# A two-layer decoder on eight cores: block inverse by columns for two pairs at once, decay rows by DMA, paired cross attention, reassociated retention

## The chip, the cores and the metric

The kernel runs on the 8 cores of one Trainium2 chip. The same program runs on each; core c owns 64 of the 512 positions of each of the 4 sequences, and computes what those need. The metric is the device time of the slowest core in microseconds. The engines are TensorE (PE), VectorE (DVE), ScalarE (ACT), GpSimd (POOL) and SyncE (SP), which here only issues DMAs. A matmul of float32 operands shows as two records in the trace.

## The reference

The input x is (4, 512, 512). Six blocks follow one another, each as x = layernorm(x + block(x)):

```python
# layer 0
Q, K = relu(x Wq' + bq) * decay, relu(x Wk' + bk) * decay      # 16 heads of 32
out  = (Q KV) / (Q . Ksum + eps)                                # KV = sum K V, Ksum = sum K
qk   = x_g' ctx_g / 8;  ret = softmax(qk) applied to ctx_g      # 8 groups of 64 rows of each sequence
h    = ternary feed-forward with quantised inputs               # 512 -> 2816 -> 512
# layer 1
q, k, v = silu(conv4(x W_qkv)); q, k = l2norm(q)/sqrt(128), l2norm(k)   # 16 heads of 128
step:  S = S exp(g_t); delta = (v_t - k_t S) b_t; S += k_t delta; o_t = q_t S
o    = rmsnorm(o silu(x W_z)) W_out
Q, K, V = x Wh, ctx Wh, ctx Wh (4 heads of 128)                 # retention
A    = max(|sum over batch of Q K' * D|, 1);  Y = groupnorm(A V);  relu(x wg) * Y wo
gene feed-forward: top 32 of 1024 logits, softmax, gather, tanh gate
```

## The kernel before, in words

`decoder` calls the stages in order; the tokens stay on chip in `x_tok` (16 tiles of 128 rows).

`linear_attention` runs over 4 batch rows. TensorE makes q, k, v (L147, L171, L181), then `kv` from k_tok and v_tok (L191) and `ksum` from k_tok and a square of ones (L196); VectorE masks both with C_HEADS (L307), and q is multiplied with both.

`cross_attention` runs over 32 units: 16 tiles t with two groups g of 64 rows. For a unit TensorE makes four score banks with the rows of the group as contraction (L445), VectorE takes maxima (L588), ScalarE exponentials with their sums (L512), VectorE and GpSimd each scale half of `probs` by the inverse sums (L602, L429), TensorE transposes them (L459) into two banks, VectorE and ScalarE copy these, and TensorE mixes (L470) 128 rows of context, of which VectorE adds the 64 that belong to the group (L616). Between these, ScalarE and VectorE make the ternary weights of the next stage (`weight_sum`, `clip_weights`, `ternary`).

`ternary_ffn` is not touched.

`delta_attention` treats 16 heads by 4 sequences, two sequences (s = 0, 1) at a time: 32 pairs. It is a pipeline written out by hand: in iteration `it`, each engine's program interleaves pair a = it (projection and convolution), t = it-1 (norms, transposes, the gram of the keys), n = it-2 (the inverse of a unit triangular matrix of 128x128 for each of 4 chunks, and the decays) and r = it-3 (the scan over 4 chunks: weigh, rest, grow, state, recall, rhs). So the order in each queue is fixed. The pieces that the change touches:
- keys are transposed to tokens (`turn_k`, L1371), squared and summed (L1670), normalised by VectorE (`normalise`, L1948, L1951), transposed back (`turn_kn`, L1387), and their gram (L1403) times beta is `n_t` (L1958);
- the inverse: SyncE writes n_t to DRAM, reads its 16x16 diagonal blocks into 64 partitions, GpSimd solves them row by row in 15 steps of two operations (`solve`, L1860, L1864), SyncE writes them back to DRAM and reads whole matrices as `u`. TensorE transposes u (`turn_u`, L1429), and `off_left` and `off_both` double the block size at levels 4, 5 and 6 (L1439, L1455, L1458; L1445, L1465, L1469), VectorE writes the results (`double`). For level 4 GpSimd prepares a masked copy (L1844);
- the decays: GpSimd multiplies a mask with g_log (L1837), TensorE sums it and adds the causal mask (`decays`, L1418, L1419), ScalarE takes exp (L1690), and VectorE multiplies it into u;
- `own_queries`, `own_gates` make q and the gate z of the core's own rows, once a head; `outputs` (L1510, L1512) makes the own rows of the result, s on its own half of the rows.

`delta_outputs` normalises, transposes and multiplies with w_out. `retention` loads its tables at its start; for each of 4 heads it projects the context to keys (L2266) and values (L2273), copies them out, makes scores (L2282), applies the mask, absolute value and maximum on VectorE, and multiplies with the values (L2290). Then gates, normalisation and the output projection. `gene_ffn` is not touched.

Of the kernel before, what the change touches and what calls it, by code (L numbers as in the profile page):

```python
# [36 lines left out]
FIRST_LEVEL, LEVELS = 4, 7  # L37
(C_IDENT, C_AFTER, C_UPTO, C_NOTYET, C_HEADS, C_ONES) = range(6)
C_LEVEL = 6
N_SQUARES = C_LEVEL + 1  # L40
# [39 lines left out]
def linear_attention(nc, A, x_tok, squares, columns, psum):  # L80
# [7 lines left out]
    with ExitStack() as ctx:  # L88
# [9 lines left out]
        k_lin, k_tok, v_tok = (sb(n, [P, TPB, D]) for n in ("k_lin", "k_tok", "v_tok"))  # L98
# [14 lines left out]
        pe_did = Steps(sem("pe_did"), each("q", KT)[1:] + each("k", TPB) + each("v", TPB) + ["kv", "ksum"]  # L113
                       + each("ratio", KT) + each("y", TPB))
        act_did = Steps(sem("act_did"), each("q_relu", KT)[1:] + each("k_relu", TPB) + each("z_eps", KT) + each("std", TPB))
        pool_did = Steps(sem("pool_did"), each("q_decay", KT) + each("x_bias", TPB))
        dve_did = Steps(sem("dve_did"), each("k_lin", TPB) + each("v_lin", TPB) + ["kv", "ksum"]
# [23 lines left out]
        def _(pe):  # L141
# [16 lines left out]
            for b in range(0, B):  # L158
# [29 lines left out]
                pe.wait_ge(*dve_did.now(b, f"v_lin{TPB - 1}"))  # L188
                for j in range(KT):
                    for c in range(TPB):  # L190
                        mm = pe.matmul(psum[4][:, j * P:(j + 1) * P], k_tok[:, c, j * P:(j + 1) * P],  # L191
                                       v_tok[:, c, j * P:(j + 1) * P], start=c == 0, stop=c == TPB - 1)
                mm.then_inc(*pe_did.step("kv"))
                for j in range(KT):
                    for c in range(TPB):
                        mm = pe.matmul(psum[5][:, j * P:(j + 1) * P], k_tok[:, c, j * P:(j + 1) * P],  # L196
                                       squares[:, C_ONES, :], start=c == 0, stop=c == TPB - 1)
                mm.then_inc(*pe_did.step("ksum"))
# [8 lines left out]
                pe.wait_ge(*dve_did.now(b, "ksum"))  # L207
# [64 lines left out]
        def _(pool):  # L272
            pool.sem_inc(*pool_did.start())
# [15 lines left out]
        def _(dve):  # L289
            dve.sem_inc(*dve_did.start())  # L290
            dve.wait_ge(rows_in, 96)
            for b in range(0, B):
# [5 lines left out]
                for j in range(TPB):  # L298
                    dve.wait_ge(*pe_did.now(b, f"v{j}"))
                    dve.tensor_tensor(v_tok[:, j, :], psum[j][:, :], b_v[:, :], ALU.add) \  # L300
                        .then_inc(*dve_did.step(f"v_lin{j}"))
# [3 lines left out]
                for name, dst, bank in (("kv", kv, 4), ("ksum", ksum, 5)):  # L305
                    dve.wait_ge(*pe_did.now(b, name))
                    dve.tensor_tensor(dst[:, :, :], psum[bank][:, :].rearrange("p (j e) -> p j e", e=P),  # L307
                                      squares[:, C_HEADS, :].unsqueeze(1).to_broadcast([P, KT, P]), ALU.mult) \
                        .then_inc(*dve_did.step(name))
# [32 lines left out]
def cross_attention(nc, A, x_tok, squares, columns, psum, raw, raw_in, w_tern, w_mean, inv_rms):  # L342
# [11 lines left out]
    with ExitStack() as ctx:  # L354
# [4 lines left out]
        probs, probs_t = sb("probs", [P, G, KT, D]), sb("probs_t", [P, G, KT, D])  # L359
        neg_max, total, inverse = (sb(n, [P, G, KT]) for n in ("neg_max", "total", "inverse"))  # L360
        stats, moments, squared = sb("stats", [P, 6]), sb("moments", [P, 2]), sb("squared", [P, TILES // 4, D])
        all_moments, std, rstd = sb("all_moments", [P, TILES, 2]), sb("std", [P, TILES]), sb("rstd", [P, TILES])
        ident = squares[:, C_IDENT, :]
        groups = [(g, j) for g in range(G) for j in range(KT)]
# [5 lines left out]
        scored = Steps(sem("scored"), [f"score{g}{j}" for g, j in groups])  # L370
        expo_did = Steps(sem("expo_did"), [f"exp{g}{j}" for g, j in groups])
        max_did = Steps(sem("max_did"), [f"max{g}{j}" for g, j in groups])
        pe_did = Steps(sem("pe_did"), each("mix", G))
# [25 lines left out]
        def has(u):  # L399
            return 0 <= u < TILES * G  # L400
# [32 lines left out]
        def _(pe):  # L433
            for e in (scored, pe_did):
                pe.sem_inc(*e.start())
# [2348 lines left out]
```

## Time and profile before

| what | us |
|---|---|
| median of 3 runs | 2732.18 (2725.05 to 2732.96) |
| span of the profiled execution, slowest core (core 1) | 2722.6 |
| spans of the eight cores | 2690.4 to 2722.6 |
| PE busy | 2324.0 (85%) |
| DVE busy | 1485.0 (55%) |
| ACT busy | 1181.9 (43%) |
| POOL busy | 755.0 (28%) |

The profile is of one execution, and the durations in this document come from it. Its span runs from the first to the last instruction of a core; the time of a run contains a little more. Busy is the time in which at least one instruction of the engine was under way. A granted clock of 1.00 is 2.4 GHz and 0.50 is 1.2 GHz. In the timeline the start of one line to the start of the next is what a group of instructions occupies, its duration also contains the pipeline's depth.

### The profile page before, as it was taken

What the parts mean: (1) busy time and instruction counts of PE and PEld (TensorE: products, weight loads), DVE (VectorE), ACT (ScalarE), POOL (GpSimd) and SP (SyncE); (2) the same over time, 40 slices, a digit from 0 to 9 for tenths busy, and PEclk for the clock granted to TensorE, in tenths of its full rate; (3) what the DMA queues carried; (4) which work ended last, traced back from release to release, by engine and by line L of the source; (5) the groups of instructions that cost most, each with busy time, mean ns of one, the idle gap of its engine ahead of it and who ended that gap; (6) DMA issues with size and microseconds to landing.
All of it is one profiled execution on the core that took longest, in us unless ns stands there. A gap on an engine that the chain in (4) does not pass through costs nothing. (4 is left out here: it accounts for less than half of the span.)

```text
span 2722.6 us, 47541 instructions; the slowest of 8 cores (2690.4 to 2722.6 us)
## 1 busy us (share of the span) xinstructions
PE 2324.0 (85%) x14218; PEld 1522.1 (56%) x14218; DVE 1485.0 (55%) x3061; ACT 1181.9 (43%) x2625; POOL 755.0 (28%) x1354
## 2 busy tenths in 40 slices
PE   7999799997566578999999999989999999986884
PEld 3444344443333255666667666767666766676462
DVE  0444566886577643555555555555555555543125
ACT  1111154564566524454545455555555554532111
POOL 1111022221456602233333324242424232321000
PEclk9999778998778778999999999999999999975887
DMA  6000130000000010111111111111111111112400
GB/s 192 2 14 0 41 122 24 32 24 27 1 1 1 1 50 18 43 43 27 43 43 43 30 49 38 48 44 28 43 43 43 28 43 43 28 27 71 130 26 8
DMA packets 160807, 106.16 MB, mean 39 GB/s; under 512 B 74288, under 2 KB 141488, under 8 KB 157232
## 3 DMA queue, kind: packets, MB, share of 16 engines
q1 hardware_dynamic: 158832, 93.41, 11.9%
q10 hardware_dynamic: 1728, 9.71, 1.2%
q8 instruction: 124, 2.03, 0.3%
q14 instruction: 123, 1.01, 0.1%
HBM read 82.65 MB, written 19.92 MB: 38 GB/s over the span
## 5 line engine op out<-in xcount | busy, mean ns | idle before, releaser
L1358 PE MATMUL bank<-da_x_t,da_weights 128*128 128x512 f32 x1024 | 531.8, 617 | 13.0 <-DVE da_conv_q L2001 9.7
L1860 POOL TENSOR_TENSOR da_outer_product<-da_blocks_in,da_blocks_inv 64x15 f32<-64x15 f32 (+7 forms) x480 | 134.2, 280 | 771.4 <-DMA da_blocks_in<-da_grams 706.0
L1931 DVE SCALAR_TENSOR_TENSOR da_conv<-bank,da_taps,da_conv 128x511 f32<-128x511 f32 (+2 forms) x384 | 286.1, 745 | 45.7 <-ACT da_conv L1655 17.4
L1358 PEld LDWEIGHTS bank<-da_x_t,da_weights 128*128 128x128 f32 x1024 | 167.9, 196 | 68.5 <-issue 66.0
L1938 DVE SCALAR_TENSOR_TENSOR da_kv<-da_kv,da_conv 128x512 f32<-128x512 f32 x128 | 100.3, 784 | 159.4 <-ACT da_kv L1662 159.4
L1864 POOL TENSOR_TENSOR da_blocks_inv<-da_blocks_inv,da_outer_product 64x15 f32<-64x15 f32 (+7 forms) x480 | 141.0, 294 | 70.2 <-POOL da_outer_product L1860 2.3
L1662 ACT ACTIVATE da_kv<-da_conv 128x512 f32<-128x512 f32 x128 | 80.7, 630 | 171.3 <-DVE da_conv L1931 169.9
L445 PE MATMUL bank<-xa_ctx_tok,xa_x_scaled 64*128 64x512 f32 x256 | 134.4, 678 | 10.7 <-DMA xa_ctx_tok<-ctx_dram 10.7
L821 PE MATMUL bank<-w_tern,tf_xq_t 128*128 128x352 bf16 x512 | 104.5, 364 | 38.2 <-DVE tf_h L1007 37.8
L429 POOL TENSOR_TENSOR xa_probs<-xa_probs,xa_inverse 128x512 f32<-128x512 f32 x64 | 67.1, 1069 | 243.8 <-DVE xa_inverse L597 243.8
L470 PE MATMUL bank<-xa_probs_t,xa_ctx_t 128*128 128x512 f32 x256 | 130.1, 635 | 0.9 <-DVE xa_w_scale L632 0.9
L512 ACT ACTIVATE xa_probs<-bank,xa_neg_max 128x512 f32<-128x512 f32 x128 | 86.8, 686 | 97.9 <-DVE xa_neg_max L588 97.1
L1496 PE MATMUL bank<-da_rest,da_kn 128*128 128x128 f32 x384 | 67.3, 298 | 56.5 <-ACT da_rest L1714 56.0
L1837 POOL TENSOR_TENSOR da_gm<-squares,da_g_log 128x512 f32<-128x512 f32 x64 | 67.2, 1052 | 163.4 <-PE bank L1419 115.3
L1496 PEld LDWEIGHTS bank<-da_rest,da_kn 128*128 128x128 f32 x384 | 56.8, 199 | 95.4 <-issue 95.3
L445 PEld LDWEIGHTS bank<-xa_ctx_tok,xa_x_scaled 64*128 64x128 f32 x256 | 50.7, 209 | 90.8 <-issue 90.8
L821 PEld LDWEIGHTS bank<-w_tern,tf_xq_t 128*128 128x128 bf16 x512 | 53.5, 110 | 84.9 <-issue 52.9
L1704 ACT ACTIVATE da_y<-bank 32x128 f32<-32x128 f32 x128 | 34.4, 269 | 152.7 <-PE bank L1445 151.1
L1655 ACT ACTIVATE da_conv<-bank,da_taps 128x512 f32<-128x512 f32 x128 | 88.0, 688 | 26.0 <-PE bank L1358 26.0
L588 DVE TENSOR_REDUCE xa_neg_max<-bank 128x1 f32<-128x512 f32 x128 | 83.3, 685 | 26.4 <-PE bank L445 25.2
L459 PEld LDWEIGHTS bank<-squares,xa_probs 128*128 128x128 f32 x512 | 61.7, 150 | 63.3 <-issue 63.1
L1662 ACT ACT_TABLE_LOAD x62 | 79.5, 1283 | 39.4 <-DVE da_conv L1931 38.9
(349 smaller groups left out, 5265.3 us busy)
## 6 DMA issues: line engine op xcount, KB each, us to landing
da_weights<-qkvz_dram SPq DMA_DIRECT2D x16, 1024.0 KB, 6.3
da_grams<-da_n_t SPq DMA_DIRECT2D x32, 512.0 KB, 3.2
da_u<-da_inverses SPq DMA_DIRECT2D x32, 512.0 KB, 4.0
raw<-gate_t_dram ACTq DMA_DIRECT2D x4, 1408.0 KB, 16.0
la_x_t<-x_t_dram SPq DMA_DIRECT2D x4, 1024.0 KB, 10.2
x_tok<-x_dram SPq DMA_DIRECT2D x1, 4096.0 KB, 29.8
xa_ctx_tok<-ctx_dram SPq DMA_DIRECT2D x16, 256.0 KB, 2.9
xa_ctx_t<-ctx_tiles_dram SPq DMA_DIRECT2D x16, 256.0 KB, 2.6
```

Source lines behind the costliest of these rows:

```text
L445: pe.matmul(psum[j][:, :], x_scaled[t % 2][64 * g:64 * g + 64, j * P:(j + 1) * P], ctx_tok[t % 2][64 * g:64 * g + 64, :], start=True, stop ...
L470: mm = pe.matmul(psum[6 + g][:, :], ctx_t[t % 2][:, n * P:(n + 1) * P], probs_t[:, g, n, :], start=n == 0, stop=n == KT - 1)
L512: act.activation(probs[:, g, j, :], psum[j][:, :], ACT.Exp, bias=neg_max[:, g, j:j + 1], accum_out=total[:, g, j:j + 1]).then_inc(*expo_di ...
L821: mm = pe.matmul(psum[k % 2 * 2 + up][:, 0:CHUNK], xq_t[s][:, c, :], gate_w(c, up, k), start=c == 0, stop=c == KT - 1)
L1358: mm = pe.matmul((k_bank, v_bank)[n][:, :], weights[h % 2][:, c, K + n, :], x_t[:, c, b, :], start=c == 0, stop=c == KT - 1)
L1496: pe.matmul(first[s], kn[s][i % DEEP][:, c, :], rest[s][:, :], start=True, stop=True) \
L1655: act.activation(conv[s][:, n, :], (k_bank, v_bank)[n][:, :], ACT.Copy, scale=taps[:, h, (K + n) * TAPS + 3:(K + n) * TAPS + 4]).then_inc( ...
L1662: act.activation(kv[s][:, n, :], conv[s][:, n, :], ACT.Tanh, scale=0.5) \
L1860: pool.tensor_tensor(product, blocks_in[:, 0:j, j:j + 1].to_broadcast(shape), blocks_inv[:, j:j + 1, j:Z0].to_broadcast(shape), ALU.mult) \
L1864: pool.tensor_tensor(blocks_inv[:, 0:j, j:Z0], blocks_inv[:, 0:j, j:Z0], product, ALU.subtract) \
L1931: dve.scalar_tensor_tensor(conv[s][:, n, k:SEQ], (k_bank, v_bank)[n][:, 0:SEQ - k], taps[:, h, (K + n) * TAPS + 3 - k:(K + n) * TAPS + 4 - k],
L1938: dve.scalar_tensor_tensor(kv[s][:, n, :], kv[s][:, n, :], 1.0, conv[s][:, n, :], ALU.add, ALU.mult) \
```

## The change

It changes six things; the stages' order stays.

1. Linear attention: v_tok gets a 129th column of ones per block, so that one group of matmuls gives kv and ksum; the result lies in two banks, and VectorE masks it in four pieces.
2. Cross attention works on whole tiles: scores of both groups in turns, probabilities unscaled, the mix of each group into its own 64 rows of one bank, and the inverse sums spread over the rows by small matmuls (`spread_inverse`); VectorE multiplies once, GpSimd adds to x_tok.
3. Delta attention, inverse: blocks of 32x32 (FIRST_LEVEL 5), solved by columns for both pairs of a head together on 128 partitions in 31 steps; level 4, `turn_u` and the masked copy are gone. VectorE transposes the blocks in 32x32 squares (`turned_inverse`). The pipeline is one iteration deeper before the inverse (n = it-3, r = it-4).
4. Decays: the sums are written to DRAM once as rows; for each pair SyncE broadcasts 8 rows to all partitions, GpSimd subtracts the column and takes the minimum with 0, ScalarE takes exp.
5. Raw keys: they are not normalised. Their inverse square sums go into beta and the gains (`scales`), the square root into v.
6. Retention is reassociated (q times Wh', scores with the raw context, the context mixed before Wh), and its tables are loaded from the start of `delta_outputs`.

The core of the diff, new lines:

```diff
@@ cross_attention, tensor
+                for g in range(G):
+                    rows = slice(64 * g, 64 * g + 64)
+                    mm = pe.matmul(score_bank(j, g)[:, :], x_scaled[t % 2][rows, j * P:(j + 1) * P],
+                                   ctx_tok[t % 2][rows, :], start=True, stop=True)
...
+                for g in range(G):
+                    mm = pe.matmul(mix_bank[64 * g:64 * g + 64, :], ctx_t[t % 2][:, n * P + 64 * g:n * P + 64 * g + 64],
+                                   probs_t[:, g, n, :], start=n == 0, stop=n == KT - 1)
@@ delta_attention, sync
+                for it in range(PAIRS + 2):
+                    if it % 2 == 0 and 2 <= it // 2 + 1 < H:
+                        weights_of(it // 2 + 1)
+                    if it % 2 == 1 and has(it - 3):
+                        inverses_of(it // 2 - 1)
+                        inverse_of(it - 3)
+                    if has(it - 2):
+                        rows_of(it - 2)
+                    if has(it):
+                        grams_of(it)
+                    if it % 2 == 1 and has(it):
+                        blocks_of(it // 2)
+                    if it % 2 == 1 and has(it - 2):
+                        inverse_of(it - 2)
@@ delta_attention, gpsimd
+                def decays(i):
...
+                        for c in range(C):
+                            did = pool.tensor_scalar(diff[i % 2][:, s, c, :], diff[i % 2][:, s, c, :], chunk_of(i, s, c, cum), 0.0,
+                                                     ALU.subtract, ALU.min)
+                    for j in range(Z0 - 1):
+                        m, after = j // 2 + 1, slice(j + 1, Z0)
+                        shape = [2 * BLOCKS, m, Z0 - 1 - j]
...
+                        pool.tensor_tensor(product, blocks_inv[:, 0:m, j:j + 1].to_broadcast(shape),
+                                           blocks_in[:, j:j + 1, after].to_broadcast(shape), ALU.mult) \
...
+                        pool.tensor_tensor(blocks_inv[:, 0:m, after], blocks_inv[:, 0:m, after], product, ALU.subtract) \
...
+                        if j == DECAYS_AT:
+                            decays(2 * h)
+                for h in range(H):
+                    solve(h)
+                    for i in (2 * h - 3, 2 * h - 2):
+                        if has(i):
+                            gated_output(i)
+                    decays(2 * h + 1)
@@ delta_attention, vector
+                def turned_inverse(i):
+                    u = u_both[i % 2]
+                    dve.wait_ge(u_in[i % 2], 16 * NB * (i // 2 + 1))
...
+                    for n in range(NB - 1):
+                        some, cols = slice(n * Z0, (n + 1) * Z0), slice(n % 2 * Z0, n % 2 * Z0 + Z0)
+                        did = dve.transpose(t_[some, :, :, cols].rearrange("p s c n -> p (s c) n"),
+                                            u[some, :, :, some].rearrange("p s c n -> p (s c) n"))
...
+                    scan(r, carry, 0)
+                    if has(a):
+                        conv_taps(a, 0, 0, "k")
+                    scan(r, remain, 1)
+                    if has(a):
+                        silu(a, 0, 0, "k")
+                        conv_taps(a, 1, 0, "k")
+                    scan(r, carry, 1)
+                    if has(n):
+                        turned_inverse(n)
+                    scan(r, remain, 2)
+                    if has(a):
+                        silu(a, 1, 0, "k")
+                        scaled_gram(a, 0)
+                    scan(r, carry, 2)
+                    scan(n, double5)
+                    scan(r, remain, 3)
+                    if has(a):
+                        conv_taps(a, 0, 1, "v")
+                    scan(n, decayed_left)
+                    if has(a):
+                        scaled_gram(a, 1)
@@ retention, tensor
+            scores(0)
+            for h in range(H):
+                if h + 1 < H:
+                    scores(h + 1)
+                mix(h)
+                if h:
+                    out(h - 1)
+            gates()
+            out(H - 1)
```

## Rows read from the trace of the kernel before

**Rows 1.** Windows of core 1 by stage: busy us of each engine, clock, DMA share, GB/s
```profile
18.60:319.00 300.40, 283.27 (x832) 139.12 (x832) 127.76 (x148) 39.19 (x65) 40.51 (x32) 0.99 0.12 37
319.00:664.00 345.00, 325.54 (x1036) 159.10 (x1036) 256.77 (x498) 176.90 (x376) 85.63 (x80) 0.89 0.16 50
...
985.00:1110.00 125.00, 107.90 (x568) 74.59 (x569) 51.82 (x93) 46.03 (x102) 19.95 (x55) 0.86 0.07 19
1110.00:2397.00 1287.00, 1189.74 (x9552) 875.25 (x9550) 734.63 (x1645) 672.85 (x1683) 417.82 (x1058) 0.98 0.14 40
2397.00:2508.00 111.00, 85.21 (x580) 75.84 (x577) 33.15 (x94) 31.40 (x82) 26.95 (x73) 0.63 0.19 55
2508.00:2555.00 47.00, 34.60 (x96) 18.68 (x96) 15.62 (x30) 7.17 (x14) 0.00 (x0) 0.86 0.00 1
2555.00:2661.00 106.00, 84.99 (x472) 63.02 (x472) 28.11 (x53) 17.30 (x33) 0.00 (x0) 0.84 0.33 100
```

**Rows 2.** Groups by line: busy us, mean ns, idle before; the ksum matmuls
```profile
L196 PE MATMUL bank<-squares,la_k_tok 128*128 128x128 f32 x128 | 14.9, 275 | 0.0
```

**Rows 3.** Timeline of PE in a steady iteration: start us, duration us
```profile
1803.06 1.06 PE L1458 MATMUL bank<-da_u,da_y 128*128 128x64 f32 x8
1803.95 0.66 PE L1502 MATMUL bank<-da_state,da_kn_t 128*128 128x128 f32 x4
...
1809.75 0.45 PE L1510 MATMUL bank<-da_delta,da_p_t 128*64 128x128 f32 x4
1810.02 0.39 PE L1512 MATMUL bank<-da_state,da_q_own 128*64 128x128 f32 x4
1810.35 2.07 PE L1519 MATMUL bank<-da_x_t,da_weights 128*128 128x268 f32 x8
...
1819.75 0.60 PE L1371 MATMUL bank<-squares,da_kv 128*128 128x128 f32 x4
1820.19 1.95 PE L1529 MATMUL bank<-da_weights,da_x_t_own 128*128 128x128 f32 x16
...
1833.29 0.39 PE L1418 MATMUL bank<-squares,da_gm 128*128 128x128 f32 x2
...
1834.56 0.66 PE L1490 MATMUL bank<-da_rhs,da_u 128*128 128x128 f32 x4
```

**Rows 4.** Timeline of PE in cross attention, full clock
```profile
549.47 3.70 PE L445 MATMUL bank<-xa_ctx_tok,xa_x_scaled 64*128 64x512 f32 x8
553.10 1.09 PE L459 MATMUL bank<-squares,xa_probs 128*128 128x128 f32 x8
```

**Rows 5.** Groups by line: VectorE's half of the scaling of probs
```profile
L602 DVE TENSOR_SCALAR xa_probs<-xa_probs,xa_inverse 128x512 f32<-128x512 f32 x64 | 57.7, 941 | 0.4 <-DVE xa_inverse L597 0.3
```

**Rows 6.** Groups by line in the steady stretch 1110 to 2397
```profile
L1439 PE MATMUL bank<-da_t,da_level 128*128 128x64 f32 x464 | 55.1, 272 | 0.0
...
L1951 DVE TENSOR_TENSOR da_kn<-bank,da_inv 128x512 f32<-128x512 f32 x58 | 40.1, 692 | 10.6 <-DVE da_inv L1948 10.1 <-PE bank L1496 0.5
```

**Rows 7.** Timeline of POOL in one solve, small and large steps
```profile
1816.15 0.22 POOL L1860 TENSOR_TENSOR da_outer_product<-da_blocks_in,da_blocks_inv 64x15 f32<-64x15 f32 x1 [22.87 <-DMA da_blocks_in<-da_grams]
1816.51 0.23 POOL L1864 TENSOR_TENSOR da_blocks_inv<-da_blocks_inv,da_outer_product 64x15 f32<-64x15 f32 x1
...
1822.56 0.31 POOL L1864 TENSOR_TENSOR da_blocks_inv<-da_blocks_inv,da_outer_product 64x64 f32<-64x64 f32 x1
1823.01 0.30 POOL L1860 TENSOR_TENSOR da_outer_product<-da_blocks_in,da_blocks_inv 64x63 f32<-64x63 f32 x1
```

**Rows 8.** Groups by line: a TENSOR_SCALAR on POOL
```profile
L772 POOL TENSOR_SCALAR tf_xn<-tf_xn 128x512 f32<-128x512 f32 x16 | 31.2, 1950 | 68.3 <-ACT tf_xn L878 68.3
```

**Rows 9.** The page's DMA issues: KB each, us from issue to landing
```profile
da_grams<-da_n_t SPq DMA_DIRECT2D x32, 512.0 KB, 3.2
da_u<-da_inverses SPq DMA_DIRECT2D x32, 512.0 KB, 4.0
```

**Rows 10.** Timeline of PE in retention
```profile
2570.82 4.02 PE L2273 MATMUL bank<-rt_w_h,rt_ctx_t 128*128 128x128 f32 x32
```

More of the change, by code:

```diff
@@ L188, in _ @@
                 pe.wait_ge(*dve_did.now(b, f"v_lin{TPB - 1}"))
+                pe.wait_ge(*pool_first.now(0, "ones"))
                 for j in range(KT):
                     for c in range(TPB):
[L191 to L198, printed above, removed]
+                        mm = pe.matmul(psum[4 + j // 2][:, j % 2 * (P + 1):(j % 2 + 1) * (P + 1)], k_tok[:, c, j * P:(j + 1) * P],
+                                       v_tok[:, c, j, :], start=c == 0, stop=c == TPB - 1)
+                    if j % 2:
+                        mm.then_inc(*pe_did.step(f"kv{j // 2}"))
                 def ratio(j):
@@ new lines, in turn @@
+            def turn(t, n):
+                if n == 0:
+                    pe.wait_ge(*expo_did.now(t, f"exp{KT - 1}{G - 1}"))
+                for g in range(G):
+                    pe.wait_ge(*(copied[g].now(t, f"copy{n - 1}") if n else copied[g].before(t, f"copy{KT - 1}")))
+                    for j in range(KT):
+                        mm = pe.transpose(turn_bank[g][:, j * P:(j + 1) * P], probs[t % 2][:, g, j, n * P:(n + 1) * P], ident)
+                    mm.then_inc(*pe_turn.step(f"turn{n}{g}"))
@@ new lines, in mix, with spread_inverse @@
+                mm.then_inc(*pe_mix.step(f"mix{n}"))
+            def spread_inverse(t):
+                pe.wait_ge(*inverse_did.now(t, "did"))
+                pe.wait_ge(*mixed_did.before(t, "did"))
+                for j in range(KT):
+                    for g in range(G):
+                        mm = pe.matmul(spread_bank[64 * g:64 * g + 64, j * P:(j + 1) * P],
+                                       inverse[t % 2][:, j, g:g + 1].to_broadcast([P, 64]), ident, start=True, stop=True)
+                mm.then_inc(*pe_mix.step("spread"))
@@ L526, in weight_sum, with copy @@
+            def copy(t, n):
+                act.wait_ge(*pe_mix.before(t, f"mix{n}"))
+                act.wait_ge(*pe_turn.now(t, f"turn{n}1"))
+                act.activation(probs_t[:, 1, n, :], turn_bank[1][:, :], ACT.Copy).then_inc(*copied[1].step(f"copy{n}"))
             def weight_sum(n):
@@ new lines, in inverses, with copy @@
+            def inverses(t):
+                dve.wait_ge(*expo_did.now(t, f"exp{KT - 1}{G - 1}"))
+                dve.wait_ge(*pe_mix.before(t - 1, "spread"))
+                dve.reciprocal(inverse[t % 2][:, :, :], total[t % 2][:, :, :]).then_inc(*inverse_did.step("did"))
+            def copy(t, n):
+                dve.wait_ge(*pe_mix.before(t, f"mix{n}"))
+                dve.wait_ge(*pe_turn.now(t, f"turn{n}0"))
+                dve.tensor_copy(probs_t[:, 0, n, :], turn_bank[0][:, :]).then_inc(*copied[0].step(f"copy{n}"))
@@ L1241, in own_rows, with keys, inverse, d_t @@
                 return slice(s * OWN, (s + 1) * OWN)
+            def keys(i, s, c):
+                return k_feat[i % KEYS][:, s, c * P:(c + 1) * P]
+            def inverse(i, s):
+                return u_both[i % 2][:, s]
+            def d_t(i, s):
+                return diff[i % 2][:, s]
+            def n_t(i, s):
+                return n_both[i % GRAMS][:, s]
+            def gain(i, s, c, which):
+                return scales[:, i % SCALES, s, which, c:c + 1]
             @block.sync
@@ L2390, in _ @@
-            dve.wait_ge(rest_in, 64)
-            dve.wait_ge(*pe_head.now(H - 1, "out"))
+                    .then_inc(*dve_attn.step("attn"))
+            dve.wait_ge(held.rest_in, 64)
+            dve.wait_ge(*pe_out.now(H - 1, "did"))
             def norm_of(k, src, names):
```

1727 lines of the change are left out of this document (832 added, 895 removed).

## The prediction

> **What bounds the kernel now.** I read the stage table first [rows 1]: one line for each stretch between two changes of code, with each engine's busy time. Five of the seven stretches are TensorE's. In linear attention it is busy 283 of 300 us, in cross attention 326 of 345, and in the steady part of delta attention 1189.7 of 1287. That steady part is 29 pipeline iterations of 44.4 us: TensorE 41.0, VectorE 734.6/29 = 25.3, ScalarE 23.2, GpSimd 14.4. So all others have room, and 3.4 us an iteration are TensorE's waits. The fill (125 us for three iterations), the drain (111 us, clock 0.63) and retention (106 us) are chains. The profiled execution spans 2722.6 us; the median of the runs is 2732.2, so about 9.6 us lie around the span or between executions, and I add them at the end.
>
> **Linear attention.** The 16 matmuls a batch row for ksum become a 129th column of v: their group goes [rows 2], 14.9 us in four batch rows, on the path, as TensorE never waits there. The 129th column costs under 1%. VectorE masks in four pieces of half the width, and two of them start while TensorE is on the second half; it ends about 0.2 us later than now per batch row. Sum: -13 us (bounds -15 and -8).
>
> **Cross attention.** Now 345 us for 16 tiles, 21.6 each. What changes for TensorE: scores of the two groups (rows 0 to 63 and 64 to 127) are issued in turns into two banks, and the mix writes 64 rows per group instead of 128 of which half are thrown away. Count and length stay, 16 matmuls of 512 columns a tile, in pairs on different halves of the array. Do such pairs run at once? In [rows 3] eight records of `outputs` (128x64 weights, 128 columns, the two batches on different halves of the output rows) take 1809.75 to 1810.35, 0.60 us; eight full-width ones of only 64 columns take 0.89 (1803.06 to 1803.95). So column halves overlap. For row halves no row exists: they cost between half and all of it; I take half, as the nearest row is the column pair. Scores are 3.63 us for four now [rows 4], so the 16 matmuls come to 7.3 us a tile in place of 14.5. 32 transposes stay: 8 x 0.44 = 3.5 (1819.75 to 1820.19) [rows 3]. The new `spread_inverse` is eight small matmuls, 0.9 (paired) to 1.8. TensorE: 11.7 us a tile.
>
> The Trainium skill (TensorEngine Tiling (Array Packing), Key Properties) says that changing the tiling mode drains TensorE; by that rule the new order, with some ten changes a tile, would pay for each. Here the 0.60 us above contain the change into and out of 64-column tiles, so the trace does not show a price that matters.
>
> VectorE: 256.8 us in the stretch [rows 1] less 57.7 for scaling probs [rows 5] less 15 (an estimate: small operations of 0.13 us, 16 stay of 128) for the reciprocals; the copy and product at 128x512 that replace the two adds cost the same. 184/16 = 11.5 us a tile. ScalarE keeps its work, 176.9/16 = 11.1. GpSimd loses the scaling and gets one add. Three engines at 11.1 to 11.7 with PSUM banks handed round cannot all be full: I add 20% for interlock, 14.1 us a tile, and weight clipping at the end of six tiles is inside that mean. 16 x 14.1 = 226, plus the first wait and cold start (the clock is 0.89 over the stretch) and the last tile's chain, 24. Total 250: -95 us. Bounds: 230 (-115), and 345 if row and column pairs both run one after the other (0).
>
> **Delta attention, work.** Removed from TensorE per iteration, start to start [rows 3]: the decay sums, 2 x 1.27 (1833.29 to 1834.56); level 4 of the doubling, four runs of 0.89 = 3.6, and its left product, whose 464 records are the same number as each of these runs' [rows 6], 1.8; the transposes of u and of kn, 4 x 0.44 = 1.8. 41.0 - 2.5 - 3.6 - 1.8 - 1.8 = 31.3 us. With today's 3.4 us of waits that is 34.7. VectorE loses the normalised keys (40.1 us in 29 iterations, 1.4 [rows 6]) and four level-4 adds of half its width (1.7, an estimate from that row), and gets six small operations for the scales with waits on itself (1.5) and three 32x32 transposes of 256 columns. These have no row: between 0.2 (a small operation) and 0.7 us (the full-width row of [rows 6]) each, I take 0.4. It stays near 25. ScalarE exchanges two table loads against scaled copies of v and stays near 22.
>
> **Delta attention, the inverse.** The block solve grows from 16x16 to 32x32 and runs once for two pairs. Its latency now lies in a loop: n_t of pair 2h+3 is made, in VectorE's order, behind `turned_inverse(2h)`, and the next `turned_inverse` (two iterations on) waits for the solve that starts from that n_t. One step of the solve now is 0.36 us for 15 elements and 0.45 for 63, start to start [rows 7]: 0.333 us plus 1.84 ns an element. After the change: 31 columns, 62 operations, 2 x 2856 elements: 20.6 + 10.5 = 31 us, 32 with the wider operand. Inside it stands `decays(2h)`: eight TENSOR_SCALAR of 128 columns. The one row of that kind is 1.95 us for 512 [rows 8]: a quarter is 0.49, with a fixed 0.2 it is 0.69; I take 0.67 plus the two small adds, 6.5 us (bounds 4.3 and 9). Four transfers: grams (four issues, 3.2 us landing), blocks (3), inverses (3), u (four issues, 4.0) [rows 9] (those are of 512 KB pieces; the new ones are smaller, in packets of 128 bytes): with issues 4.8, 4.0, 4.0, 5.5. Loop latency 32 + 6.5 + 18.3 = 57 us. From `turned_inverse` to the next second n_t VectorE does half of its iteration, 13 us. The loop takes 70 us for two iterations, 35 each.
>
> So two bounds fall together, 34.7 by TensorE's work and 35 by the loop. Where TensorE stands in the loop's stall its clock falls, as in the drain; I take 36 us. What is late next if either goes is the other. `decays(2h+1)` after the solve waits for its rows behind `inverses_of` on SyncE's queue, about 10 us; it is hidden by the 31 us until the next blocks land. The row transfers (512 KB a pair, the size of the grams now) lie beside all that.
>
> The Trainium skill (SBUF - State Buffer) says that a VectorE operation with two SBUF inputs and a GpSimd operation that reads SBUF hold each other off. By that rule the denser VectorE would stretch the solve; by row 1823.01 behind 1822.56 [rows 7] the spacing is 0.45 with VectorE half busy. It enters as the slow case below.
>
> **Delta attention, sum.** Gates and decay sums are now ahead of the loop, 18 us. Four fill iterations without scan or doubling, about 23 us (an estimate: just over half of a steady one); the first solve delays the fourth: 132 us to iteration 4. Then 28 x 36 = 1008. Drain: the last solve's 57 us less the 11 already run, then the rest of that iteration and two more of scan chain at low clock, 50: 96 us. 1236 against 125 + 1287 + 111 = 1523: -287.
>
> **The end.** `delta_outputs` loses two reductions of 128x2048 and an operation on the last pair: -4 of 47 us (four times the 0.69 us of [rows 6] for each reduction would be 5). Its SyncE queue now loads retention's tables under those 43 us, where TensorE is 35 us busy, so they are hidden; were the first pieces late, head 0 would wait some landings of the size of [rows 9], 4 to 10 us. Retention drops k and v projections and their copies: per head four matmul groups of about 4 us [rows 10] (one of 3.7 for the keys) become two and a small one, and `scores(h+1)` covers the attn chain. 17 us a head become 8.5: -34; the back projection and `out(3)` behind the gates give back 7. -27 us (bounds -15, -35).
>
> Sum: -13 - 95 - 287 - 4 - 27 = -426. 2722.6 - 426 + 9.6 = 2306 us.
>
> **Rivals.** (a) The loop is shorter than I think, or its stall is absorbed, and interlock alone decides at 33 us: 28 x 3 = -84, 2222. For it: transfers are smaller than their rows. Chance 17%. (b) The tile pairs do not overlap with fp32 and 512 columns: TensorE stays at 19 us a tile, cross attention near 345: 2400. Against it is the column pair in [rows 3]; nothing speaks on row pairs. 12%. (c) The loop is longer, 82 us, because GpSimd's steps at 128 partitions or beside a fuller VectorE cost 0.6 us, or since TensorE's interlock is 20%: 41 us an iteration, 2306 + 140 = 2446. 20%. (d) Slower than before: the solve decides everything. The gain of 426 us is used up at 36 + 436/28 = 51.6 us an iteration, a loop of 103 us, a solve of 65: from about 1.0 us per step instead of 0.50. The place is GpSimd's columns; every row of the solve speaks against it. 3%. (e) The forecast's own case: 47%. The last 1% is no change, by several halves at once.
>
> **How the numbers follow.** The forecast is the likeliest case. A range of 8 in 10 reaches from past (a) (iterations of 31 to 32 us) to (c): 2170 to 2450. A measurement tells 0.3%, 8 us, from no change: faster 0.96, same 0.01, slower 0.03.
>
> **What would show it.** Steady iterations of 70 to 74 us a pair, VectorE idle before the transpose of u on a DMA every second iteration, TensorE 31 us busy in each. The solve: 38 us from the first column to the last with eight scalar operations inside. Cross attention near 250 us with scores in 3.7 us per four pairs of groups. If iterations all have equal length and no DMA wait stands before the transposes, the loop was not the bound. If scores of a tile take 7 us, pairing failed.

## The result and the profile after

| | us |
|---|---|
| before, median of 4 runs | 2732.57 |
| after, median of 4 runs | 2541.33 (2539.34 to 2557.66) |
| ratio | 0.931 (95% interval 0.925 to 0.937) |
| forecast | 2306 (2170 to 2450) |
| span of the profiled execution, slowest core (core 5) | 2539.1 |

The kernel is 7% faster, and 235 us slower than forecast. In some executions a half of the chip runs at a lower clock and the time is some per cent longer; the single times and the narrow ranges below are of the other executions.

Each core's span and clock (two of eight). Before, all cores lay within 1.2%.

```profile
core 5: 2539.1 us, clock 0.862
...
core 7: 2378.4 us, clock 0.874
```

That is the first surprise: 160 us between cores that do the same work. In the next execution cores 2 and 3 were the slow ones (2538 and 2528), cores 0 and 1 took 2418 and 2398: slow cores come in neighbouring pairs, and not always the same.

The stages of core 5, columns as in [rows 1]. The lines are linear attention, cross attention, then delta attention's fill, its 28 steady iterations and its drain, `delta_outputs`, retention:

```profile
17.80:307.00 289.20, 270.66 (x704) 125.50 (x704) 128.24 (x155) 39.29 (x65) 40.31 (x32) 0.98 0.12 38
307.00:588.00 281.00, 229.47 (x1292) 109.42 (x1292) 187.65 (x325) 177.11 (x377) 36.32 (x32) 0.91 0.19 62
912.00:1055.40 143.40, 97.67 (x465) 56.66 (x464) 66.39 (x126) 63.47 (x166) 38.05 (x89) 0.83 0.20 32
1055.40:2260.70 1205.30, 931.84 (x6984) 630.73 (x6982) 678.84 (x1592) 564.50 (x1616) 531.20 (x1212) 0.88 0.32 40
2260.70:2366.00 105.30, 75.22 (x565) 63.15 (x564) 39.29 (x114) 27.28 (x83) 38.75 (x93) 0.54 0.31 61
2366.00:2409.00 43.00, 33.55 (x96) 17.00 (x96) 11.36 (x28) 8.03 (x16) 0.00 (x0) 0.89 0.97 281
2409.00:2477.00 68.00, 55.58 (x336) 43.99 (x336) 18.62 (x39) 8.51 (x17) 0.00 (x0) 0.90 0.14 43
```

Cross attention takes 281 us and not 250, and delta attention's fill and drain are each about 10 us over their forecast. But most of the miss is in the steady part. There, 28 iterations take 43.0 us each (forecast 36), and TensorE is busy 33.3 of them at a clock of 0.88. On core 7 the same stretch:

```profile
1062.90:2094.80 1031.90, 897.77 (x6984) 606.36 (x6982) 679.50 (x1593) 562.71 (x1616) 539.05 (x1212) 0.94 0.30 46
```

36.9 us each. So the question is what core 5 waits for and core 7 less. Its page, DMA issues, and GpSimd's timeline in one solve (start, duration):

```profile
da_diff<-da_decay_sums SPq DMA_DIRECT2D x32, 512.0 KB, 24.3
```

```profile
1260.75 0.42 POOL L1877 TENSOR_TENSOR da_blocks_inv<-da_blocks_inv,da_outer_product 128x121 f32<-128x121 f32 x1
1267.38 3.00 POOL L1848 TENSOR_SCALAR da_diff<-da_diff,da_cum 128x128 f32<-128x128 f32 x4 [6.22 <-DMA da_diff<-da_decay_sums]
```

The decay rows of a pair, 512 KB, land 24.3 us after their issue; the median landing of the pipeline's other transfers is 2 to 7 us. On the cores of this execution the median landing in the delta stage is 21.6 to 25.0 us on cores 0, 1, 4, 5 and 16.0 to 16.4 on 2, 3, 6, 7, and these are the slow and the fast cores. At column 20 the solve stands still until they are there, with all that its inverses release behind it. GpSimd waits 468.6 us for these rows in core 5's steady part, but only 74 of them stand inside the solve (12 waits of 1 to 10 us). The other 394 (14 waits of 22 to 33 us) stand behind it, before the decays of the second pair:

```profile
1315.81 2.78 POOL L1848 TENSOR_SCALAR da_diff<-da_diff,da_cum 128x128 f32<-128x128 f32 x4 [31.13 <-DMA da_diff<-da_decay_sums]
```

There GpSimd has time: over the whole stage these decays make the solves start under 4 us later in all than their blocks allow.

TensorE shows something else. Its timeline on core 5, in the middle of one group of 16 records of one line, and the DMA totals of the stretch 1381 to 1403:

```profile
1391.07 0.33 PE L1485 MATMUL bank<-da_t,x_tok 64*64 64x64 f32 x2
1406.17 1.75 PE L1485 MATMUL bank<-da_t,x_tok 64*64 64x64 f32 x14 [14.78 <-issue]
```

```profile
DMA packets 920, 0.47 MB, mean 21 GB/s; under 512 B 0, under 2 KB 920, under 8 KB 920
## 3 DMA queue, kind: packets, MB, share of 16 engines
q1 hardware_dynamic: 920, 0.47, 8.6%
issues: line engine op xcount, KB each, median us to landing
da_grams<-x_tok SPq DMA_DIRECT2D x4, 32.0 KB, 8.8
```

There is no semaphore wait between these matmuls, and yet TensorE stands for 14.8 us. In that stretch only the 512-byte packets of the rows move, at 21 GB/s and 8.6% of the DMA engines, no packet of an instruction queue is among them, and the grams issued at 1394.39 land after 8.8 us (their median on this core is 2.1). The instruction packets follow in the next 4 us:

```profile
q1 hardware_dynamic: 1174, 0.17, 29.3%
q14 instruction: 2, 0.02, 3.4%
q8 instruction: 1, 0.02, 1.5%
```

Core 5 has 19 such stalls inside a group (over 1.5 us each) in the delta stage, 151 us in all; core 7 has 6, 23 us; the kernel before had none on any core.

### The profile page after: what moved, and what is told of

Same layout as the page of the kernel before. It is cut to its first block and busy times, and to the rows that moved or that the text cites. A ratio compares the mean times of both kernels' runs of the same rounds, so it can differ in the third digit from the quotient of the medians.

```text
span 2539.1 us, 41332 instructions; the slowest of 8 cores (2378.4 to 2539.1 us)
## 1 busy us (share of the span) xinstructions
PE 1908.3 (75%) x11560; PEld 1164.1 (46%) x11560; DVE 1370.0 (54%) x2878; ACT 1080.3 (43%) x2612; POOL 847.7 (33%) x1512
## 5 line engine op out<-in xcount | busy, mean ns | idle before, releaser
L1439 PE MATMUL bank<-da_x_t,da_weights 128*128 128x512 f32 x1024 | 526.0, 641 | 15.6 <-issue 14.1
L1848 POOL TENSOR_SCALAR da_diff<-da_diff,da_cum 128x128 f32<-128x128 f32 x256 | 182.1, 728 | 525.8 <-DMA da_diff<-da_decay_sums 525.7
L1873 POOL TENSOR_TENSOR da_outer_product<-da_blocks_inv,da_blocks_in 128x126 f32<-128x126 f32 (+22 forms) x496 | 188.6, 380 | 186.2 <-DMA da_blocks_in<-da_grams 118.1
L1877 POOL TENSOR_TENSOR da_blocks_inv<-da_blocks_inv,da_outer_product 128x126 f32<-128x126 f32 (+22 forms) x496 | 192.7, 389 | 71.9 <-POOL da_outer_product L1873 1.3
L1941 DVE SCALAR_TENSOR_TENSOR da_v_feat<-bank,da_taps,da_v_feat 128x511 f32<-128x511 f32 (+2 forms) x192 | 143.2, 746 | 45.5 <-ACT da_v_feat L1676 31.3
L1941 DVE SCALAR_TENSOR_TENSOR da_k_feat<-bank,da_taps,da_k_feat 128x511 f32<-128x511 f32 (+2 forms) x192 | 143.5, 747 | 31.1 <-ACT da_k_feat L1676 16.8
L1485 PE MATMUL bank<-da_t,x_tok 32*32 32x32 f32 (+1 forms) x1536 | 74.8, 217 | 97.5 <-DVE da_t L1984 67.8
L1501 PE MATMUL bank<-da_u,da_y 32*32 32x32 f32 (+1 forms) x1536 | 82.6, 217 | 72.0 <-issue 69.1
L852 PE MATMUL bank<-w_tern,tf_xq_t 128*128 128x352 bf16 x512 | 104.3, 365 | 40.1 <-DVE tf_h L1038 40.1
L1501 PEld LDWEIGHTS bank<-da_u,da_y 32*32 32x32 f32 (+1 forms) x1536 | 73.4, 129 | 82.1 <-issue 82.1
L460 PE MATMUL bank<-squares,xa_probs 128*128 128x128 f32 x512 | 73.5, 287 | 36.9 <-DVE xa_probs_t L625 30.7
L813 POOL TENSOR_SCALAR tf_h<-tf_h 128x1408 f32<-128x1408 f32 x16 | 79.0, 4936 | 51.5 <-ACT tf_h L945 50.9
## 6 DMA issues: line engine op xcount, KB each, us to landing
da_diff<-da_decay_sums SPq DMA_DIRECT2D x32, 512.0 KB, 24.3
```

Source lines behind the costliest of these rows:

```text
L460: mm = pe.transpose(turn_bank[g][:, j * P:(j + 1) * P], probs[t % 2][:, g, j, n * P:(n + 1) * P], ident)
L813: pool.tensor_scalar(h[i % 2][s][:, :], h[i % 2][s][:, :], ROUND - 128.0, ROUND + 127.0, ALU.max, ALU.min) \
L852: mm = pe.matmul(psum[k % 2 * 2 + up][:, 0:CHUNK], xq_t[s][:, c, :], gate_w(c, up, k), start=c == 0, stop=c == KT - 1)
L1439: mm = pe.matmul(project_bank[s][:, :], weights[h % 2][:, c, K + n, :], x_t[:, c, b, :], start=c == 0, stop=c == KT - 1)
L1485: mm = pe.matmul(out[right, c * z:(c + 1) * z], n_t(i, s)[left, c, right], t_[left, s, c, 0:z], start=True, stop=True)
L1501: mm = pe.matmul(out[left, C * HP + c * z:C * HP + (c + 1) * z], y[s][right, c, :], u[right, c, right], start=True, stop=True)
```

## The experiments

Theory A: the landing of the rows lies in the solve's loop. Rival B: the loop or TensorE's waits are longer for another reason. First, the rows left out after the second pair:

```diff
-                    if has(it - 2):
+                    if it - 2 in (0, 1):
                         rows_of(it - 2)
```

> The decay rows are fetched for the first two pairs only; later pairs compute their decays from what stands in the buffers, so the numbers are wrong and the work of every engine is the same. Theory A (the landing of the rows, 16 to 25 us against a solve of 31, lies in the loop of the solve): the solve loses its gap before the decays, all pair periods become 70 to 72 us on every core, the delta stage takes about 1240 to 1270 us on all cores (now 1290 to 1475), and the kernel about 2330 us. Rival B (the loop or TensorE's waits are longer for another reason: clock, interlock): the stage stays above 1400 us on the slowest core and the kernel above 2480.

2325.8 to 2331.0 us, ratio to before 0.859 (0.857 to 0.861). The delta stage takes 1248 to 1264 us on all cores, no pair of cores stands out. That is the forecast of theory A to 2 us, and B falls. But this run leaves out the transfers themselves and not only the wait for them, so it cannot tell the landing in the solve from what the transfers hold up.

The next runs change how the same bytes are read. First rows of 4 KB (the transfers that write the rows, once before the loop, change to match and are not shown):

```diff
-    sums_dram = nc.dram_tensor("da_decay_sums", (TILES, H, P), F32, kind="Internal").ap()
+    sums_dram = nc.dram_tensor("da_decay_sums", (2, H, TILES // 2, P), F32, kind="Internal").ap()
...
-                                 sums_dram[b * C:(b + S) * C, h, :].partition_broadcast(P)).then_inc(rows_in, 16)
+                                 sums_dram[i % 2, h].rearrange("t p -> (t p)").partition_broadcast(P)).then_inc(rows_in, 16)
```

> The decay sums stand in DRAM so that the eight rows of a pair are one piece of 4 KB: 128 packets of 4 KB in place of 1024 of 512 bytes, same bytes. If the number of packets sets the landing, it falls from 16 to 25 us to 5 or less and the kernel comes near 2330 us. If it is set by 128 partitions reading the same place in DRAM, the landing stays at 16 to 25 us and the kernel at about 2540.

2314.6 and 2316.3 us, ratio 0.855 (0.853 to 0.857). Its row transfers and the steady part of core 5:

```profile
da_diff<-da_decay_sums SPq DMA_DIRECT2D x30, 512.0 KB, 3.9
```

```profile
1036.90:2033.70 996.80, 889.07 (x6984) 600.57 (x6983) 681.13 (x1594) 562.46 (x1616) 534.42 (x1217) 0.95 0.19 48
```

35.6 us an iteration, no stall inside a group on any core. So the layout of one DRAM tensor is worth 226 us. But 128 partitions still read one place; what helped could be the packets' number or where they lie. Eight copies, each read by 16 partitions, and then the same eight issues from one copy:

```diff
+    for r in range(8):
+        some = slice(16 * r, 16 * r + 16)
+        sp.dma_start(diff[i % 2][some, :, :, :].rearrange("p s c n -> p (s c) n"),
+                     sums_dram[r, b * C:(b + S) * C, h, :].partition_broadcast(16)).then_inc(rows_in, 16)
```

> The decay sums stand eight times in DRAM, and each 16 partitions read a copy of their own: the same 1024 packets of 512 bytes, in eight issues. If reading the same place sets the landing, it falls to about 5 us behind the last issue (8 issues take about 3.5 us) and the cores become alike. If the number of packets sets it, it stays at 16 to 25 us.

> As the run with eight copies of the decay sums, but all eight issues of 16 partitions read the one copy. If it was the copies that helped, the landing goes back to 16 to 25 us and the kernel to about 2450 to 2540. If it was the splitting into eight issues, it lands in 4 us as there, kernel about 2320.

2321.8 us with eight copies, 2496.7 with one. The landing of one of the eight issues, with copies (core 5) and with one copy (core 7, the slowest; 8.5 to 10.7 us on the others):

```profile
da_diff<-da_decay_sums SPq DMA_DIRECT2D x240, 64.0 KB, 3.9
```

```profile
da_diff<-da_decay_sums SPq DMA_DIRECT2D x232, 64.0 KB, 13.3
```

1024 packets of 512 bytes are no trouble where their reads are spread; splitting the issue alone helps little. What is wrong with the place? The eight rows of a pair stand 16 heads of 512 bytes apart, 8192 bytes. One row more per tile (the writes, once before the loop, again change to match):

```diff
-    sums_dram = nc.dram_tensor("da_decay_sums", (TILES, H, P), F32, kind="Internal").ap()
+    sums_dram = nc.dram_tensor("da_decay_sums", (TILES, H + 1, P), F32, kind="Internal").ap()
```

> One issue of 1024 packets of 512 bytes as in the changed kernel, but the eight rows of a pair stand 8704 bytes apart in DRAM in place of 8192. If the even distance of 8 KB puts them on one place of the memory, the landing falls to about 4 us and the kernel to about 2320. If not, it stays at 16 to 25 us, about 2540.

```profile
da_diff<-da_decay_sums SPq DMA_DIRECT2D x30, 512.0 KB, 4.2
```

2318.8 us. Same issue, same packets, same 128 readers; in the reads only the distance is 8704 in place of 8192, and the landing falls from 24.3 to 4.2 us. So the cost is many readers of rows at an even distance of 8 KB, and either cure is enough: another distance, or fewer readers for each copy. Why that distance is bad inside the memory, no run shows.

The Trainium skill (DMA: Bandwidth & Descriptors, Latency and other measured facts) states that copies lose rate at a row pitch of large powers of two: 207 GB/s at a pitch of 512 KiB between 128 partitions, 164 at 2 MiB, 103 at 4 and 8 MiB. It adds that at 4 MiB padding by 4 KiB restored the rate and by 192 bytes did not, and that its mechanism is an inference. This case agrees in kind, at a pitch of 8 KB with every partition reading the same rows, and a pad of 512 bytes was enough here.

Would asking earlier have done as well? A third buffer, rows asked for one iteration ahead:

```diff
-            diff = [sb(f"diff{d}", [P, S, C, P]) for d in range(2)]
+            diff = [sb(f"diff{d}", [P, S, C, P]) for d in range(3)]
...
-                    if has(it - 2):
-                        rows_of(it - 2)
+                    if has(it - 1):
+                        rows_of(it - 1)
```

> A third buffer for the decay rows, which are asked for one iteration (about 35 us) earlier; nothing else changes. Theory A: the landing of 16 to 25 us is then covered, no core waits for the rows inside the solve, the pair period is 70 to 74 us on every core, kernel about 2330 to 2350 us. Rival B: above 2480. Rival C (the row transfers slow the transfers of grams, blocks and inverses wherever they stand): 2380 to 2450, with landings of u above 4 us.

2446 to 2474 us, ratio 0.909 (0.902 to 0.916): nearer to rival C than to A, though past its range of 2380 to 2450 and without its sign (u lands in 2.7 us and not in over 4). GpSimd no longer waits for the rows at all; what it waits for on core 1 is

```profile
POOL da_outer_product L1873 <- DMA da_blocks_in<-da_grams: 457.5, 15, 35.5
```

the blocks, as everything else is late: TensorE still has 15 stalls inside groups on that core, 120 us. Hiding the latency does not help where the transfer holds up others. To price that alone, the transfers run as they are but nobody reads or waits for them:

```diff
-                    sp.dma_start(diff[i % 2][:, :, :, :].rearrange("p s c n -> p (s c) n"),
+                    sp.dma_start((diff[i] if i < 2 else spare)[:, :, :, :].rearrange("p s c n -> p (s c) n"),
```

> The changed kernel with the row transfers as they are (512-byte rows 8 KB apart, one issue a pair), but from the third pair on they go into a buffer that nobody reads, and the decays are computed from stale rows (wrong numbers). So nobody waits for the landing; what is left of the loss is what the transfers do to others. Theory A1 (only the landing in the solve costs): as with the rows fetched once, about 2330 us. Theory A2 (a transfer in flight also holds up the instruction packets, so that TensorE stands in the middle of a group of matmuls, 150 us in 19 stalls on the slowest core, and the grams, inverses and blocks behind it): 2400 to 2480 us, stalls inside a group still there on the slowest cores.

2405.2 us, against 2326 to 2331 without the transfers: 77 us with no one computing from what lands, as theory A2 has it. This is one execution, the fastest of six, so 77 is rather the least that the transfers cost others. TensorE's waits on core 3, first this run, then the one without the transfers (waited for; us in total, times, longest):

```profile
PE bank L1502 <- issue: 36.9, 8, 8.3
PE bank L1486 <- DVE da_t L1987: 34.9, 8, 14.2
...
PE bank L1561 <- issue: 27.5, 4, 14.3
...
PE bank L1486 <- issue: 19.7, 3, 10.3
```

```profile
PE bank L1485 <- DVE da_t L1986: 75.8, 16, 16.1
PE bank L1527 <- ACT da_rest L1731: 27.9, 48, 3.5
```

So both theories hold a part. How large each is, the loop shows. These are means of its three parts over the 14 steady periods of two iterations: the solve, from its end to the transposes of u, and from these to the next solve, which is the work of VectorE and TensorE up to the next n_t, with the grams and the blocks.

| us | solve | to the transposes | to the next solve | period |
|---|---|---|---|---|
| changed kernel, core 5 | 44.6 | 9.7 | 32.1 | 86.4 |
| changed kernel, core 7 | 40.1 | 7.7 | 26.3 | 74.1 |
| 4 KB rows, core 5 | 39.3 | 7.3 | 24.5 | 71.1 |
| rows unread, core 3 | 39.3 | 10.1 | 28.4 | 77.8 |

Of the 15.3 us that core 5 loses in a period against the version with 4 KB rows, 5.3 stand inside the solve (74 us over the stage's 14 periods). The other 10 stand where no wait for the rows shows: 2.4 in the travel of the inverses, and 7.6 in the part of VectorE and TensorE, in which the stalls of TensorE lie. The landing inside the solve is about a third of the loss, what the transfer holds up about two thirds.

In this trace an instruction packet waits until a row transfer is through: in core 5's steady part 28 row transfers are under way for 585 us of 1205, and 2 of 134 instruction packets begin before the last microsecond of one, while 52 begin in that last microsecond. That the stalls of TensorE are waits for these packets fits the times, as they end when the packets come, but no run shows it by itself. The Trainium skill (DMA: Bandwidth & Descriptors, Queues, rings and completion order) states that a DMA engine goes round its queues packet by packet, typically 9 to 17 and at most 64 descriptors before it changes. If the 1024 descriptors lie evenly on 16 engines, an engine's share is 64 (an estimate), so one issue could be a single turn; but in the run with eight issues of an eighth each the stalls stayed, 15 of them and 120 us on core 7. So that rule alone does not explain it, and how the transfer holds the others up stays open.

Then the loop. With 4 KB rows, what does the solve's own length cost? Two runs on that version: only 16 of its 31 columns (its first line was `ROWS, DECAYS_AT = Z0 // 2, 20`); and, with all columns, the decays of the first pair behind the last column:

```diff
-            ROWS, DECAYS_AT = Z0 // 2, 20
+            ROWS, DECAYS_AT, COLUMNS = Z0 // 2, 10, 16
...
-                    for j in range(Z0 - 1):
+                    for j in range(COLUMNS):
```

```diff
-                        if j == DECAYS_AT:
-                            decays(2 * h)
...
                     solve(h)
+                    decays(2 * h)
```

> On the version with rows of 4 KB: the solve stops after 16 of its 31 columns (the inverses are incomplete, the numbers wrong), which takes about 15 us out of the loop: from 70 to 55 for two iterations. What is left is TensorE's own work with its waits: 69 us for two iterations if its 3.4 us of waits stay (kernel about 2295), 66 us if the waits shrink to interlock alone (rival a of the prediction, about 2255), and below 64 only if neither held.

> On the version with rows of 4 KB: the decays of the first pair are made behind the last column of the solve in place of inside it, while the inverses travel. Where the loop of the solve is the bound (70.5 us for two iterations, TensorE 63 busy in them), the loop loses 6.4 to 7.5 us and TensorE with its waits takes over at 66 to 68: 14 times 3 to 4 us, kernel about 2255 to 2275 against 2312. If TensorE's interlock (34.7 us an iteration) is the bound as much, the gain is under 15 us.

2195.2 us with half a solve, 2212 to 2216 with the moved decays, ratio 0.815 (0.809 to 0.821), the best version here, 13% under the changed kernel (2215 to 2541). Its steady part on core 5:

```profile
1032.30:1935.20 902.90, 852.54 (x6984) 579.01 (x6984) 679.22 (x1594) 561.18 (x1616) 539.68 (x1217) 1.00 0.21 53
```

The period of two iterations falls from 71.2 to 64.5 us, which is as far as half a solve takes it (64.3): TensorE's work is the bound, 32.25 us an iteration, of which 30.4 busy, and the clock is 1.00 where it was 0.95. I had expected 66 to 68 here, and 2255 us or more with half a solve. The gain is 100 us and not 40 to 60, because TensorE's waits vanish almost wholly (94 us in the steady part) and the fill and the drain shorten too (delta stage 1140 to 1145 us on all cores, from 1240 to 1250). GpSimd's 6.8 us for the decays (1267.38 to 1274.17 in the timeline of the changed kernel) now run while the inverses travel: the solve takes 33.0 us and not 39.3, and from its end to the transposes it is 8.4 and not 7.3.

The same move without the new layout:

> The changed kernel with its rows as they are (8 KB apart), and only the decays of the first pair moved behind the solve's last column. The solve no longer waits for a landing, and the loop loses 6.4 us and the wait of 5 to 10 us. If the landing inside the solve is most of the loss: 2350 to 2400 us. If the held-up instruction packets and the transfer's length are most of it: 2430 to 2500 us.

2354.4 us, the fastest of six executions; by core the delta stage of the profiled one takes 1233 to 1328 us. The move takes the landing and GpSimd's 6.8 us out of the solve, 187 us together, but 139 us stay to the version that has both. That is what the transfers hold up when nobody waits for them inside the solve, and it is more than the 77 above. A likely reason, which no run tests: with the rows unread the loop takes 77.8 us a period and TensorE's work 64.5, so that some stalls of TensorE cost nothing; here the loop is shorter and TensorE has less room.

Last, cross attention, two runs on the best version. The row pair undone (the second group's scores are computed from the first group's rows), and VectorE's clipping cut short:

```diff
-                    rows = slice(64 * g, 64 * g + 64)
+                    rows = slice(0, 64)
```

```diff
-                dve.tensor_scalar(raw[:, n, :], raw[:, n, :], w_scale[:, k:k + 1], -1.0, ALU.mult, ALU.max)
+                dve.tensor_scalar(raw[:, n, 0:256], raw[:, n, 0:256], w_scale[:, k:k + 1], -1.0, ALU.mult, ALU.max)
...
```

> On the version with 4 KB rows and the decays behind the solve: in cross attention both groups' score matmuls use rows 0 to 63 (the second group's scores are wrong), so that two matmuls that follow each other no longer lie on different rows of the array. If the row pair is what halved the scores, 16 of them take 7.3 us a tile in place of 4.2, their busy sum goes from 81 to about 134 us, and the kernel takes 35 to 50 us more than 2216. If the halving came from elsewhere (the 64 rows alone), nothing changes.

> On the same version: VectorE clips only 256 of 2816 columns of each weight piece (wrong numbers), which takes 18 of 20 us of its work out of tiles 8 to 13 of cross attention. If VectorE's clipping is why those tiles take 18 us and not 14.7, cross attention is 15 to 18 us shorter, the kernel about 2200. If ScalarE's conversions or the lower clock are why, under 6 us.

Score matmuls by line: the kernel before (core 1), paired (the changed kernel) and unpaired:

```profile
L445 PE MATMUL bank<-xa_ctx_tok,xa_x_scaled 64*128 64x512 f32 x256 | 134.4, 678 | 10.7 <-DMA xa_ctx_tok<-ctx_dram 10.7
```

```profile
L450 PE MATMUL bank<-xa_ctx_tok,xa_x_scaled 64*128 64x512 f32 x256 | 80.7, 714 | 15.2 <-DMA xa_ctx_tok<-ctx_dram 11.9 <-ACT xa_probs L529 3.3
```

```profile
L450 PE MATMUL bank<-xa_ctx_tok,xa_x_scaled 64*128 64x512 f32 x256 | 149.4, 713 | 11.4 <-DMA xa_ctx_tok<-ctx_dram 11.1 <-ACT xa_probs L529 0.4
```

2269.4 us, +54, a little past the 35 to 50 expected: the pair on different rows of the array is what halves the scores (same 0.71 us each, about half the sum). Short clipping gives 2199.0, -16, and cross attention takes 278 to 282 us in place of 292 to 296 on all cores, so the clipping costs that much. It does not explain all of the longer tiles: with short clipping three of the last eight still take 17.0 to 19.0 us and not 14.7, and why is not shown.

## Why the prediction was wrong

**The step that failed** is in "Delta attention, the inverse": "The row transfers (512 KB a pair, the size of the grams now) lie beside all that". The sum has no term for them. I priced the new transfer by its bytes, from [rows 9], and never asked how its packets lie in DRAM: 128 partitions read the same eight rows, 8 KB apart. It landed in 16 to 25 us and not 3 to 4. It made the solve wait (5.3 us a period on core 5), and it held up instruction packets and the other transfers (10 us a period), which the prediction did not think of at all. The rows of the second pair are another matter: they came later than the "about 10 us" of the prediction (waits of 22 to 33), but stayed "hidden by the 31 us until the next blocks land", as it said. With the layout repaired and nothing else, the kernel takes 2315 us against the 2306 forecast. Part of that nearness is luck: in the table below cross attention falls 31 us short, and retention and delta attention give back 14. I had no rival for the slow transfer: (c) has a longer loop (41 us an iteration, 2446), but by GpSimd's steps, and its price is under what came (43.0).

Step by step, forecast and measured (first matmul of a stage to that of the next, core 1 before, core 5 after):

| | forecast | changed kernel | with 4 KB rows |
|---|---|---|---|
| linear attention | -13 | -12 | -12 |
| cross attention | -95 | -63 | -64 |
| delta attention | -287 | -66 | -292 |
| `delta_outputs` | -4 | -3 | -2 |
| retention | -27 | -38 | -36 |

- *Linear attention*: right.
- *Cross attention*: right in mechanism, the term was mis-sized. Scores and mix take 8.4 us of TensorE a tile (forecast 7.3, before 14.5): eight pairs at about 1.05 us. The first tiles follow each other at 14.6 to 15.6 us (forecast 14.1). But the last eight take 15.2 to 19.8, 17.6 in the mean, and "weight clipping at the end of six tiles is inside that mean" is where it fails: clipping is 20 us of VectorE in tiles that now have no room for it, and 16 of them show in the time. The base was too high as well: core 1, from which [rows 1] come, had a granted clock of 0.88 over this stage, and cores 2 to 7 took 332 to 341 us with 0.93 to 0.95. On core 5, before and after, the stage gains 38 us and not 63. Rival (b) falls: the pairs overlap.
- *TensorE's work in delta attention*: 31.3 us forecast; where nothing holds it, every second iteration takes 31.6. Its "today's 3.4 us of waits" do not come along: 32.25 an iteration in the best version. So TensorE's side is nearer to rival (a), 33 us by interlock, and my two bounds did not fall together: the loop alone was the bound.
- *The loop*: 70 us forecast, 71.2 in the run with 4 KB rows, and 70 to 74 in the later periods of core 7, where the rows were in time. The solve takes 39.3 us with its eight scalar operations (38 forecast). VectorE waits there for u, every second iteration, as said:

```profile
1788.22 1.33 DVE L1984 STREAM_TRANSPOSE da_t<-da_u 32x256 f32<-32x256 f32 x3 [4.48 <-DMA da_u<-da_inverses]
```

- *Fill and drain*: 132 and 96 forecast; 143 and 105 on core 5, 127 and 104 with 4 KB rows.
- *Retention*: 36 to 38 us gained, past the bound of 35. A head takes 7.5 us and not 8.5; four times the 9.5 us that this saves is already the whole gain, so the 7 us that I had given back for the back projection and `out(3)` do not show.
- *(d)*: nothing of it; GpSimd's steps cost what [rows 7] say.

The test that I wrote down would have found it: the periods of the slow core are mostly 81 to 101 us and not 70 to 74, and GpSimd waits for the rows inside the solve, where the prediction had no wait.

## What to carry to other kernels

Price a new transfer by the addresses of its packets, not by its bytes: where many partitions read the same DRAM rows, put what is read together side by side, or break an even distance. A transfer that moves slowly costs twice, for who waits for it and for what stands behind it, so another buffer hides only the first (here 67 to 95 us of 226); TensorE idle for microseconds inside a group of matmuls without a wait is its sign, as is a spread between cores that do equal work. And when a loop is the bound, look what in it is not of the loop: here 6.8 us of other work inside the solve were worth 100.

## What the runs showed of the hardware that was not expected

- 128 partitions that read eight 512-byte rows 8192 bytes apart: 24.3 us; 8704 bytes apart: 4.2; as one row of 4 KB: 3.9; from eight copies: 3.9 an issue.
- The same transfer takes 16 us on some cores and 25 on others of one execution, and the slow cores come in neighbouring pairs that change between executions.
- While it is in flight hardly an instruction packet begins (on the slowest core 2 of 134 before a transfer's last microsecond), and TensorE stops for up to 15.5 us inside a group of matmuls.
- Two fp32 matmuls of 64 rows each on different row halves cost little more than one: 149.4 us of score matmuls become 80.7.
